# Layer 3's cross-attention: folded query weights replaced by projected queries and 32-row scores

### Which function is being tuned?

```python
H, D, C1, C2 = 16, 32, 256, 128          # x: (2, 1024, 256), ctx: (2, 64, 128)
xn = _ln(x, lnx_g, lnx_b)
yn = _ln(y, lny_g, lny_b)
q = jnp.einsum('bsc,hcd->bhsd', xn, wq)
k = jnp.einsum('btc,hcd->bhtd', yn, wk)
v = jnp.einsum('btc,hcd->bhtd', yn, wv)
a = jax.nn.softmax(jnp.einsum('bhsd,bhtd->bhst', q, k) * D ** (-0.5), axis=-1)
o = jnp.einsum('bhst,bhtd->bhsd', a, v)
o = o.transpose(0, 2, 1, 3).reshape(x.shape[0], x.shape[1], H * D)
x_out = x + o @ li1_w + li1_b
h = jax.nn.gelu(_ln(x_out, ln3_g, ln3_b) @ li2_w + li2_b, approximate=False)
return x_out + h @ li3_w + li3_b
```

### Which lines change?

The stage gets a function of its own. Nothing is folded: TensorE projects the queries of a pair of tiles with the query weights as they were loaded, ScalarE copies them, and the scores of each head are a matmul over its 32 rows of queries and keys, four heads on four row groups and into four banks. Values are not masked any more; each head product takes 64 rows of probabilities and writes 32 rows of a bank. Scores, softmax, transposes, head products and output go by pairs, with the transposes of a pair in two halves and the next but one pair's queries between them; queries and transposed probabilities share banks 4 and 5. Left out below: the setup of semaphores, the output projection (the same eight matmuls a tile), the GpSimd part and the first lines of the VectorE part.

```diff
-        def finish(sb):
-            wq_t = sb("wq_t", [P, HD // P, D])
-            turns = [([wq[:, dc, c * P:(c + 1) * P] for c in (2 * q, 2 * q + 1) for dc in range(DC)],
-                      wq_t[:, 2 * q:2 * q + 2, :].rearrange("p c d -> p (c d)")) for q in range(2)]
-            return wq_t, wo, turns, wk, wv
-        return loads, finish
+        return loads, (wq, wk, wv, wo)
...
+def stage_projected_attention(core, plan, following, x_in, x_out):
+
+    nc, ps = core["nc"], core["ps"]
+    context = core["ctx_norm_t"]
+    CH, G, LANES = L3_HEADS * L3_WIDTH // P, GROUP, L3_WIDTH
+    TURN, OUT = 4, 2
...
+        keys, values, ctx_twice = sb("keys", [P, CH, B, KEYS]), sb("values", [P, B, CH * P]), sb("ctx_twice", [P, B, 2, KEYS])
+        q = sb("q", [P, 2, CH, PAIR])
+        ex, mx, sm = sb("ex", [P, 2, 2, G, CH, KEYS]), sb("mx", [P, 2, G, CH]), sb("sm", [P, 2, G, CH])
+        pt = sb("pt", [P, 2, 2, 2, G * P])
+        heads = sb("heads", [P, 2, 2, 2, 2, P])
...
+                def queries(j):
+                    for h in range(2):
+                        if j >= 2:
+                            pe.wait_ge(probs_stored, 4 * (j - 2) + h + 1)
+                        elif j == 1:
+                            pe.wait_ge(q_stored, h + 1)
+                        for c in (2 * h, 2 * h + 1):
+                            for dc in range(DC):
+                                last = nc.tensor.matmul(ps[:, 4 + h, (c % 2) * PAIR:(c % 2 + 1) * PAIR],
+                                                        wq[:, dc, c * P:(c + 1) * P],
+                                                        core["xt"][:, dc, PAIR * j:PAIR * (j + 1)],
+                                                        start=(dc == 0), stop=(dc == DC - 1))
+                        last.then_inc(q_ready, 1)
+
+                def scores(j):
+                    pe.wait_ge(q_stored, 2 * (j + 1))
+                    if j >= 1:
+                        pe.wait_ge(centred, 2 * j)
+                    for u in range(2):
+                        for c in range(CH):
+                            for g in range(G):
+                                lanes = slice(LANES * g, LANES * (g + 1))
+                                at = (CH * u + c) * KEYS
+                                last = nc.tensor.matmul(ps[:, g, at:at + KEYS], q[lanes, j % 2, c, u * P:(u + 1) * P],
+                                                        keys[lanes, c, j // (PAIRS // B), :], start=True, stop=True)
+                    last.then_inc(scores_ready, 1)
+
+                def turn(j, u):
+                    pe.wait_ge(probs_ready, 2 * j + u + 1)
+                    for m in range(2):
+                        if u == 1 and j + 2 < PAIRS:
+                            pe.wait_ge(q_stored, 2 * (j + 2) + m + 1)
+                        elif u == 1:
+                            pe.wait_ge(probs_stored, 4 * j + m + 1)
+                        elif j >= 1:
+                            pe.wait_ge(probs_stored, 4 * (j - 1) + 2 + m + 1)
+                        else:
+                            pe.wait_ge(q_stored, 2 + m + 1)
+                        for g in range(G):
+                            last = nc.tensor.transpose(ps[:, 4 + m, g * P:(g + 1) * P],
+                                                       ex[:, j % 2, u, g, 2 * m:2 * m + 2, :].rearrange("p c k -> p (c k)"),
+                                                       core["ident"][:, :])
+                        last.then_inc(probs_turned, 1)
+
+                def head_products(j):
+                    if j >= 1:
+                        pe.wait_ge(out_added, j)
+                    if j >= TURN:
+                        pe.wait_ge(norm_stored, j - TURN + 2)
+                    for u in range(2):
+                        for m in range(2):
+                            pe.wait_ge(probs_stored, 4 * j + 2 * u + m + 1)
+                            for g in range(G):
+                                for e in range(2):
+                                    head = G * (2 * m + e) + g
+                                    half = slice(KEYS * e, KEYS * (e + 1))
+                                    last = nc.tensor.matmul(
+                                        ps[LANES * g:LANES * (g + 1), 6 + e, (2 * m + u) * P:(2 * m + u + 1) * P],
+                                        values[half, j // (PAIRS // B), LANES * head:LANES * (head + 1)],
+                                        pt[half, j % 2, u, m, g * P:(g + 1) * P], start=True, stop=True)
+                    last.then_inc(heads_ready, 1)
+
...
+                queries(0)
+                for c in range(CH):
+                    last = nc.tensor.matmul(ps[:, 6, c * P:(c + 1) * P], wk[:, c * P:(c + 1) * P], context[:, :],
+                                            start=True, stop=True)
+                last.then_inc(keys_ready, 1)
+                pe.wait_ge(ctx_twice_made, 1)
+                for b in range(B):
+                    last = nc.tensor.matmul(ps[:, 2 + b, :], ctx_twice[:, b].rearrange("p a k -> p (a k)"), wv[:, :],
+                                            start=True, stop=True)
+                last.then_inc(values_ready, 1)
+                queries(1)
+                pe.wait_ge(keys_stored, 1)
+                pe.wait_ge(values_stored, 1)
+                for j in range(PAIRS + TURN):
+                    if j < PAIRS:
+                        scores(j)
+                    if j >= TURN:
+                        pe.wait_ge(heads_stored, 2 * min(j - 1, PAIRS))
+                        norm_turn(pe, j - TURN, tiles_of(core["xn"]))
+                    if OUT <= j < PAIRS + OUT:
+                        output(j - OUT)
+                    if 1 <= j <= PAIRS:
+                        turn(j - 1, 0)
+                    if 1 <= j and j + 1 < PAIRS:
+                        queries(j + 1)
+                    if 1 <= j <= PAIRS:
+                        turn(j - 1, 1)
+                        head_products(j - 1)
...
+                store_queries(0)
+                act.wait_ge(keys_ready, 1)
+                copy_bank(nc, keys[:, :, :, :].rearrange("p c b k -> p (c b k)"), ps[:, 6, :]).then_inc(keys_stored, 1)
+                store_queries(1)
+                for j in range(PAIRS + TURN):
+                    if j >= TURN:
+                        norm_store(act, j - TURN, [(core["xt"], gamma, beta)])
+                    if j < PAIRS:
+                        exponential(2 * j)
+                    if 1 <= j <= PAIRS:
+                        store_probs(j - 1, 0)
+                    if j < PAIRS:
+                        exponential(2 * j + 1)
+                    if 1 <= j and j + 1 < PAIRS:
+                        store_queries(j + 1)
+                    if 1 <= j <= PAIRS:
+                        store_probs(j - 1, 1)
+                        store_heads(j - 1)
...
+                for j in range(PAIRS + OUT + 1):
+                    for u in range(2 if j < PAIRS else 0):
+                        if u == 0:
+                            dve.wait_ge(scores_ready, j + 1)
+                        s = ps[:, 0:G, u * CH * KEYS:(u + 1) * CH * KEYS].rearrange("p g (c k) -> p g c k", k=KEYS)
+                        nc.vector.tensor_reduce(mx[:, u], s, AX_X, ALU.max)
+                        dve.drain()
+                        if j >= 2:
+                            dve.wait_ge(probs_turned, 4 * (j - 2) + 2 * u + 2)
+                        nc.vector.tensor_tensor(ex[:, j % 2, u], s, mx[:, u].unsqueeze(3).to_broadcast([P, G, CH, KEYS]),
+                                                ALU.subtract).then_inc(centred, 1)
+                    if OUT + 1 <= j:
+                        norm_normalise(dve, j - OUT - 1, tiles_of(x_out), tiles_of(core["xn"]))
+                    if OUT <= j < PAIRS + OUT:
+                        k = j - OUT
+                        dve.wait_ge(out_ready, k + 1)
+                        dve.wait_ge(bias_added, k + 1)
+                        x2 = pair_of(x_out, k)
+                        nc.vector.tensor_tensor(x2, ps[:, 6, :], x2, ALU.add).then_inc(out_added, 1)
+                        dve.drain()
+                        norm_measure(dve, k, tiles_of(x_out))
+                    for u in range(2 if j < PAIRS else 0):
+                        tile = ex[:, j % 2, u].rearrange("p g c k -> p (g c) k")
+                        total = sm[:, u].rearrange("p g c -> p (g c)")
+                        dve.wait_ge(exped, 2 * j + u + 1)
+                        nc.vector.tensor_reduce(total, tile, AX_X, ALU.add)
+                        dve.drain()
+                        nc.vector.reciprocal(total, total)
+                        dve.drain()
+                        nc.vector.tensor_tensor(tile, tile, total.unsqueeze(2).to_broadcast([P, L3_HEADS, KEYS]),
+                                                ALU.mult).then_inc(probs_ready, 1)
...
```

(99 more changed lines are left out.)

### Where does the old version spend its time?

One profiled execution on the slowest core, in us unless ns is written; L12 is line 12 of the kernel. 1 busy time (PEld: TensorE's weight loads), 2 busy tenths in 40 slices (PEclk: granted clock), 3 DMA queues, 4 the chain that ended last, 5 costly groups with the idle time before them and its releaser, 6 DMA issues. The chain is left out here.

```text
span 2157.7 us, 34105 instructions
## 1 busy us (share of the span) xinstructions
PE 1944.7 (90%) x12515; PEld 1495.0 (69%) x12579; DVE 1183.3 (55%) x2344; ACT 927.2 (43%) x1890; POOL 545.2 (25%) x974
## 2 busy tenths in 40 slices
PE   6995996787989899999999799799898899999997
PEld 5663885576657566666666588555686788888897
DVE  4873222447866488888888444387333632323332
ACT  4221001324746688888888423233332422222232
POOL 2012322240225322222222233201132212122232
PEclk9997996598999999999999999899999999999999
DMA  3004552013006933344440300300000436564684
GB/s 102 1 1 145 167 155 54 24 25 34 1 1 184 269 82 77 88 99 99 99 99 11 116 20 10 65 1 1 16 1 32 156 127 188 155 200 149 192 289 157
DMA packets 169669, 198.94 MB, mean 92 GB/s; under 512 B 43627, under 2 KB 139907, under 8 KB 163361
## 3 DMA queue, kind: packets, MB, share of 16 engines
q1 hardware_dynamic: 157840, 183.67, 29.2%
q0 software_dynamic: 10944, 13.03, 3.2%
q10 hardware_dynamic: 720, 0.07, 0.0%
HBM read 162.45 MB, written 36.70 MB: 92 GB/s over the span
## 5 line engine op out<-in xcount | busy, mean ns | idle before, releaser
L3104 DVE TENSOR_REDUCE l3s_mx<-banks 128x1 f32<-128x1024 f32 x256 | 308.5, 1216 | 22.6 <-PE banks L2998 22.0
L1317 PE MATMUL banks<-l3f_xrt,l3f_w 128*128 128x256 f32 (+1 forms) x1536 | 275.5, 340 | 1.5 <-issue 1.5
L1317 PEld LDWEIGHTS banks<-l3f_xrt,l3f_w 128*128 128x128 f32 x1536 | 248.1, 191 | 26.9 <-issue 1.7
L2998 PE MATMUL banks<-l_stack 128*128 128x512 bf16 x960 | 249.0, 381 | 9.0 <-PEq L44 6.1
L1602 DVE TENSOR_SCALAR l3f_sg<-banks 128x256 f32<-128x256 f32 (+1 forms) x192 | 72.0, 375 | 280.3 <-PE banks L1317 280.3
L1384 ACT ACTIVATE l3f_sg<-l3f_sg 128x256 f32<-128x256 f32 (+1 forms) x192 | 72.3, 376 | 201.8 <-DVE l3f_sg L1602 201.8
L3095 ACT ACTIVATE x_features<-banks,l3s_mx 128x1024 f32<-128x1024 f32 x128 | 142.4, 1113 | 25.6 <-DVE l3s_mx L3104 24.2
L2998 PEld LDWEIGHTS banks<-l_stack 128*128 128x128 bf16 x1024 | 100.3, 98 | 73.7 <-issue 8.7
L3095 ACT ACTIVATE xn_tokens<-banks,l3s_mx 128x1024 f32<-128x1024 f32 x128 | 142.5, 1113 | 18.7 <-DVE l3s_mx L3104 18.6
L1330 PE MATMUL banks<-l3f_w,l3f_ht 128*128 128x256 f32 x624 | 138.5, 379 | 0.0
L3014 PE MATMUL banks<-ident,xn_tokens 128*128 128x128 f32 x832 | 120.7, 277 | 18.7 <-DVE l_shared L3067 9.9
(11 more groups left out here) (547 smaller groups left out, 3595.3 us busy)
## 6 DMA issues: line engine op xcount, KB each, us to landing
l3f_w<-in_L_ffn_gate_up_w_dram SPq DMA_DIRECT2D x24, 2048.0 KB, 8.3
l3f_w<-in_L_ffn_down_w_dram SPq DMA_DIRECT2D x24, 1024.0 KB, 7.4
l0f_w<-in_L_ffn_W_dram SPq DMA_DIRECT2D x16, 1024.0 KB, 7.1
l_stack<-l_q_part SPq DMA_DIRECT2D x64, 256.0 KB, 6.2
l_stack<-l_k_part SPq DMA_DIRECT2D x64, 256.0 KB, 11.8
l_q_part<-l_stack SPq DMA_DIRECT2D x24, 256.0 KB, 3.9
l_k_part<-l_stack SPq DMA_DIRECT2D x24, 256.0 KB, 4.2
l_values<-l_shared SPq DMA_DIRECT2D x16, 256.0 KB, 4.1
```

Source lines behind the costliest of these rows:

```text
L1317: last = nc.tensor.matmul(ps[:, f % 4, h * PAIR:h * PAIR + size(t)], w1_sb[:, p, dc, h * FF + f * P:h * FF + (f + 1) * P], xrt[:, p, dc, 0 ...
L2998: last = nc.tensor.matmul(ps[:, 2 * (v % SCORES) + h, :], stack[p][0][s][:, r, si * P:(si + 1) * P], stack[p][1][s][:, r, h * 512:(h + 1) ...
L3104: nc.vector.tensor_reduce(mx[:, v % RING:v % RING + 1], ps[:, 2 * (v % SCORES):2 * (v % SCORES) + 2, :].rearrange("p a n -> p (a n)"), AX_ ...
```

### How fast was the old version?

| | us |
|---|---|
| median of 3 runs (lowest to highest) | 2156.38 (2153.66 to 2159.11) |
| the profiled execution's own time | 2159.36 |
| its span in the trace | 2157.7 |
| TensorE matmuls, busy | 1944.7 (90%) |
| VectorE, busy | 1183.3 (55%) |
| ScalarE, busy | 927.2 (43%) |

### What was predicted before the run?

The prediction took TensorE to bound the cross-attention loop. With 12 us off the loop, 6 to 7 us off the setup and an even drain, all on the path, it forecast 2136 us, range 2121 to 2151.

### Did it help?

Run time went down by 1.1%.

The kernel with the change takes 2134.42 us (median of 4 runs, 2133.38 to 2136.59); the kernel before took 2155.66 us beside it (4 runs, 2153.66 to 2159.11). The ratio is 0.9892, with a 95% interval of 0.9881 to 0.9904: 1.1% faster. The profiled execution took 2135.23 us, 2133.5 us of it in the trace.

What follows compares the result with a forecast made beforehand.

Steps and rivals of the forecast that it cites:

- TensorE holds the loop: Cross-attention loop: TensorE sets the pace, and VectorE's long idle time there (16.5 us) ends with the score matmuls.
- The pair of tiles before: Old cross-attention loop: tiles follow each other every 86.2/12 = 7.2 us, so 14.4 us a pair.
- VectorE's floor: Cross-attention loop: VectorE works about 5.8 us a tile, so a pair cannot take less than 11.6 us.
- The new steps of a pair: New loop on TensorE: queries 3.5 us, 64 scores on 32 rows 2.4 us, 64 head products about 2.1 us.
- Seven spacings of a pair: Loop: fifteen tile spacings, 107 us, become seven of a pair at 13.3 to 14 us, about 95 us: 12 us less.
- The setup: Ahead of the loop: transposes, masked blocks and folds, 17.7 us, become queries, keys and values, about 11 us: 6 to 7 less.
- The drain: After the last scores: coarser, by pairs instead of tiles, but counted as even.
- The way to slower: Loop: handovers over banks 4 and 5 do not overlap VectorE's work; pair 18 us, kernel 2165 us; chance of slower 0.06.

### Why was the prediction right in its time, and where its steps were off?

The change makes the kernel 21.2 us faster at the median (2155.66 to 2134.42 us, ratio 0.9892), and 2136 us had been forecast. The main cause is that TensorE, which sets the pace of this stage's loop, has less to do for a pair of tiles: it is busy for 12.81 us of a steady pair instead of 15.17, and the pair takes 13.31 us instead of 16.45. Of the 22.7 us that the stage loses in the trace, 14.4 lie in the loop, 6.75 ahead of it and 1.55 in the drain. The savings that the prediction named, 12 us for the loop and 6 to 7 for the setup, make 18 to 19 us; its forecast took off 20.

**TensorE holds the loop: right.** With half of the score matmuls left out of the kernel before, and nothing else moved, its steady pair fell to 13.65 us and the kernel to 2139.07 us. After the change it still holds it: with about 1.1 us a pair taken off VectorE (12.44 to 11.38 us busy) the steady pair stayed at 13.31 us.

**The pair of tiles before, put at 14.4 us: wrong size.** It was 12 subtractions divided into a window of 86.2 us. The window cut into the first of the twelve, which had begun before it; the eleven that start in it, from 1424.29 to 1504.59 us, make ten spacings of 8.0 us. The steady maxima on VectorE, which start at 1444.75, 1453.95 and 1461.20 us, show spacings of 9.20 and 7.25 us by turns, 16.45 us a pair. The total of the fifteen spacings, 107 us, was right all the same, because the first tiles follow each other at 3.4 to 5.9 us. The same division made VectorE's floor 11.6 us a pair, where its records show 12.4 us busy.

**A wait that the prediction did not have.** The longer spacing held 1.28 us in which TensorE, ahead of the layer norm's transposes, waited for ScalarE to copy the heads out of the same bank. The new function does these transposes behind the scores, when that copy is long done. Moved there alone in the kernel before, they made it 2152.99 us, ratio 0.9982 (0.9973 to 0.9992), and the loop 4.4 us shorter in the trace. In a steady pair of the changed kernel TensorE's idle time fell only from 1.28 to 0.50 us, as two new waits of 0.25 us came in, while its busy time fell by 2.36 us. No run has the new matmuls in the old order, so this split is read from the traces.

**The new steps of a pair, put at 3.5 us for queries, 2.4 us for scores and 2.1 us for head products: the first right, the others too high.** They take 3.55, 1.94 and 1.14 us. The scores were priced at layer 2's mean weight load, 9.5/256 = 0.037 us. That mean is over eight runs of 32 instructions, of which two ran at the lower clock level (granted 0.50, 2.09 us for the matmuls) and six at the upper (1.17 us). At the upper level a load takes 0.98/32 = 0.031 us, and 64 of them would be 1.96 us.

The 64 score instructions on four row groups start 0.030 us apart. On the whole array an instruction of 256 columns starts 0.22 us behind the one ahead of it (the queries) and one of 128 columns 0.12 us (the transposes), so 64 columns would be about 0.06 us, an estimate from these. That one score instruction lasts 0.27 us shows no overlap of row groups by itself, since a transpose, on the whole array, lasts as long. The Trainium skill, "TensorE: Matmul & The Clock Gate", Part 3 on packing small matmuls, says that matmuls at different tile positions of the array run at the same time; the trace agrees.

The head products were priced at layer 2's rate, where 32 instructions of 128 rows and 32 columns out take 8.5/8 = 1.06 us. Here 64 of them, on 64 rows, take 1.21 us. By these rates, using the halves of the rows side by side, instead of multiplying zeros in one of them, nearly halved the step. The Trainium skill, "TensorEngine Tiling (Array Packing)", Available Configurations, lists four tiles of 128 x 32 and eight of 64 x 32, and the two rates fit that.

**Seven spacings of a pair, about 95 us: nearly right.** They took 90.5 us, two at the start of 10.4 and 14.3 us and five of 12.9 to 13.3 us; the second tile of the last pair comes 2.4 us later, which makes the loop's 92.92 us. The first two were 5.0 us longer together than the same stretch of the kernel before. TensorE waited there for VectorE (5.18 us) and then ran at the lower clock level (granted 0.50), and 64 score instructions took 3.69 us instead of 2.01. The prediction had no such term, and no run separates what the clock cost of it. The 13.3 us of a steady pair were met by luck, by errors that cancel: the old pair was put 2 us too low, and of the savings about as much was not counted, namely the wait and the gap beside it (1.45 us), the head products (0.9 us) and 0.5 us of the scores, against 0.8 us for the waits on banks 4 and 5.

**The setup, 6 to 7 us less: right to the first subtraction (6.75 us), by another split.** Ahead of the first scores it was 12.57 us, not 11, against 17.65 us. The first sixteen query instructions ran at 0.41 us each, mostly at the lower of TensorE's two clock levels, 1.2 GHz (the granted clock is 0.54 over these sixteen, and TensorE's last work before it came after 9.27 us of idle time), and the second sixteen at 0.23 us. The other 1.67 us come from the first scores, which are finished sooner. TensorE was idle for 17.65 - 14.90 = 2.75 us of the old setup and for none of the new one. That the setup counts in full was shown with half of the folds left out: the first scores and the MLP both came 2.83 us earlier.

**The drain, put as even, gave 1.55 us.** No run takes it apart. In the trace of the kernel after, the drain still has the wait for the copied heads, 1.24 us ahead of the layer norm's transposes, twice.

**The way to slower did not happen.** The handovers over banks 4 and 5 were to make a pair 18 us and the kernel 2165 us (by the prediction's own terms 18 us a pair make about 2169 us). They show as two waits of 0.25 us a pair; in TensorE's order the output projection and the queries of other pairs lie between them.

### What carries over to other kernels?

Take the period of a pipelined loop from the starts of one instruction over several steady turns, not from a count in a window: the count includes pieces that the window cuts, and the fill of the pipeline has a pace of its own, here faster than the steady state before the change, and after it slower in one spacing. Where a small contraction was made to fit the array by masks or folded weights, price the direct form in row and column groups from a stage that already runs it; here the direct scores with their projection cost 5.5 us a pair where the folded ones cost 6.9, and the setup of the folds went too. Before giving the credit to the arithmetic, move each step that waits for a copy to the place that it has in the new version, in the old kernel: here that move alone was worth 4 us, beside 21 for the whole change. And look at the clock of a new loop's first turns: where one engine has to wait there, as TensorE did for 5.18 us, the turns behind it can run at the lower level (granted 0.50 there).

### What did the runs show of the hardware that was not expected?

A matmul instruction on 64 rows with 32 columns out, f32, 128 columns moved, costs 1.21/64 = 0.019 us when two halves of the rows and four groups of columns are used in turn, against 1.06/32 = 0.033 us on 128 rows with the four groups alone. On 32 rows with 64 columns moved it costs 2.01/64 = 0.031 us, where layer 2 takes 1.17/32 = 0.037 us with twice the columns. The weight loads of these 64 take 1.88 us in the timeline, 0.029 us each, which points to the loads and not the columns as the price; no run separates the two.
